# A two-layer attention ranker: a new order of stages in each block's period, and second-layer keys laid out by transfers

## What was changed

- PE's and ScalarE's order within a block's period is changed: the attend of unit 2b-1 (first layer) and the second layer's scores of unit 2b-2 stand ahead of the block's first-layer projection; batches stand ahead of scores of unit 2b; the second layer's scores of unit 2b-1 stand ahead of the second place of batches. VectorE's logit and batches move likewise.
- The second layer's keys of even units go from PSUM to a new tile kt2 in one ScalarE write, and from there to k_diag2 in four transfers; odd units keep the four writes.
- y2, the first layer's output, has three buffers instead of two.

```diff
+            def spread_keys2(u):
+                if u > 0:
+                    sp.wait_ge(scores_out, NTH[1, u - 1] + 1)
+                sp.wait_ge(bank_drained, USE["k", 1, u] + 1)
+                sp.sem_inc(sp_gate, 1)
+                for h in range(HEADS):
+                    r = slice(h * ATT, (h + 1) * ATT)
+                    sp.dma_start(k_diag2[r, h, :], kt2[r, :]).then_inc(k2_spread, DMA)
...
+                if a_unit(2 * b):
+                    spread_keys2(2 * b)
                 if a_unit(2 * b - 1):
                     spread_probs(1, 2 * b - 1)
...
+                elif u % 2 == 0:
+                    pe.wait_ge(k2_spread, (u // 2 + 1) * HEADS * DMA)
                 pe.wait_ge(bank_drained, USE["q", n, u] + 1)
...
             for b in range(BLOCKS + 2):
+                if a_unit(2 * b - 1):
+                    attend(0, 2 * b - 1)
+                if b < BLOCKS and a_unit(2 * b - 2):
+                    scores(1, 2 * b - 2)
                 if a_block(b):
                     project1(b)
-                if a_unit(2 * b - 2) and a_block(b):
-                    scores(1, 2 * b - 2)
                 if a_unit(2 * b - 3):
                     attend(1, 2 * b - 3)
-                if a_unit(2 * b - 1):
-                    attend(0, 2 * b - 1)
-                if a_block(b):
-                    scores(0, 2 * b)
                 if b == BLOCKS:
                     scores(1, 2 * b - 2)
                 for w in FILLS.get((b, 0), ()):
                     batch(w)
+                if a_block(b):
+                    scores(0, 2 * b)
                 if a_unit(2 * b - 1):
                     project2(2 * b - 1)
...
                 if a_unit(2 * b - 2):
                     attend(1, 2 * b - 2)
+                if a_unit(2 * b - 1):
+                    scores(1, 2 * b - 1)
                 for w in FILLS.get((b, 1), ()):
                     batch(w)
-                if a_unit(2 * b - 1):
-                    scores(1, 2 * b - 1)
                 if a_block(b):
                     attend(0, 2 * b)
...
-                for h in range(HEADS):
-                    r = slice(h * ATT, (h + 1) * ATT)
-                    last = nc.scalar.activation(k_diag2[r, h, :], bank(("k", 1, u))[r, :], ACT.Identity,
-                                                bias=bias[r, 5:6])
-                last.then_inc(bank_drained, 1)
+                if u % 2 == 0:
+
+                    if u > 0:
+                        act.wait_ge(k2_spread, u // 2 * HEADS * DMA)
+                    nc.scalar.activation(kt2[:, :], bank(("k", 1, u))[:, :], ACT.Identity,
+                                         bias=bias[:, 5:6]).then_inc(bank_drained, 1)
+                else:
+                    for h in range(HEADS):
+                        r = slice(h * ATT, (h + 1) * ATT)
+                        last = nc.scalar.activation(k_diag2[r, h, :], bank(("k", 1, u))[r, :], ACT.Identity,
+                                                    bias=bias[r, 5:6])
+                    last.then_inc(bank_drained, 1)
...
             for b in range(BLOCKS + 2):
+                if a_unit(2 * b - 1):
+                    relu(0, 2 * b - 1)
+                if a_block(b):
+                    first_keys(b)
+                if b < BLOCKS and a_unit(2 * b - 2):
+                    exponential(1, 2 * b - 2)
                 if a_block(b):
                     first_layer(b)
-                if a_unit(2 * b - 2) and a_block(b):
-                    exponential(1, 2 * b - 2)
                 if a_unit(2 * b - 3):
                     relu(1, 2 * b - 3)
-                if a_unit(2 * b - 1):
-                    relu(0, 2 * b - 1)
...
-                if a_unit(2 * b - 1):
-                    exponential(1, 2 * b - 1)
                 if b + 1 in PRODUCT:
                     bags(b + 1)
                 if a_block(b + 1):
                     fields(b + 1)
+                if a_unit(2 * b - 1):
+                    exponential(1, 2 * b - 1)
                 if a_unit(2 * b):
                     second_layer(2 * b)
...
-                if a_unit(2 * b - 2):
-                    shift(1, 2 * b - 2)
                 if a_block(b + 1):
                     scale(b + 1, 0)
                 if a_unit(2 * b - 2):
+                    shift(1, 2 * b - 2)
                     normalise(1, 2 * b - 2)
-                if a_block(b):
-                    shift(0, 2 * b)
                 if a_unit(2 * b - 3):
                     logit(2 * b - 3)
                 if a_block(b):
-                    normalise(0, 2 * b)
+                    shift(0, 2 * b)
                 for w in FILLS.get((b, 1), ()):
                     batch(w)
                 if a_block(b):
+                    normalise(0, 2 * b)
                     shift(0, 2 * b + 1)
```

More of the change, by code:

```diff
@@ L200, in build @@
         y1 = sb("y1", [P, COLS])
-        y2 = [sb(f"y2_{b}", [P, COLS]) for b in range(2)]
+        y2 = [sb(f"y2_{b}", [P, COLS]) for b in range(3)]
         qt1 = [sb(f"qt1_{b}", [P, COLS]) for b in range(2)]
         qt2 = sb("qt2", [P, COLS])
+        kt2 = sb("kt2", [P, COLS])
         kt1 = sb("kt1", [P, 2, COLS])
@@ L251, in build @@
         k_spread = sem("k_spread")
+        k2_spread = sem("k2_spread")
         residual_out = sem("residual_out")
@@ L466, in project2 @@
             def project2(u):
-                y = y2[u % 2]
+                y = y2[u % 3]
                 pe.wait_ge(relu_done[0], u + 1)
@@ L504, in attend @@
                     pe.sem_inc(pe_gate, 1)
-                    nc.tensor.matmul(to[:, :], w2[:, 3, :], y2[u % 2][:, :], start=True, stop=False)
+                    nc.tensor.matmul(to[:, :], w2[:, 3, :], y2[u % 3][:, :], start=True, stop=False)
                 pe.wait_ge(bank_drained, USE["v", n, u] + 1)
@@ L608, in fields, with first_keys @@
                 nc.scalar.activation(by_key(y1)[:, :, 0:GATHERED], y, ACT.Copy).then_inc(bank_drained, 1)
-            def first_layer(b):
+            def first_keys(b):
                 act.wait_ge(bank_filled, USE["k", 0, 2 * b + 1] + 1)
@@ L617, in first_layer @@
                                          bias=bias[:, 1:2]).then_inc(bank_drained, 1)
+            def first_layer(b):
                 act.wait_ge(bank_filled, USE["q", 0, 2 * b + 1] + 1)
@@ L654, in relu @@
                 act.wait_ge(o_out[n], u + 1)
-                if u >= 2:
-                    act.wait_ge((o_out[1], logit_done)[n], u - 1)
-                nc.scalar.activation((y2, z)[n][u % 2][:, :], (ps_o1[u % 2], ps_o2)[n][:, :], ACT.Relu,
+                if n == 0 and u >= 3:
+                    act.wait_ge(o_out[1], u - 2)
+                if n == 1 and u >= 2:
+                    act.wait_ge(logit_done, u - 1)
+                nc.scalar.activation((y2[u % 3], z[u % 2])[n][:, :], (ps_o1[u % 2], ps_o2)[n][:, :], ACT.Relu,
                                      bias=out_bias[:, n:n + 1]).then_inc(relu_done[n], 1)
```

## What the kernel has to compute

```python
def _attn_block(y, QW, Qb, KW, Kb, VW, Vb, RW, Rb):
    b, f, _ = y.shape
    Q = (y @ QW.T + Qb).reshape(b, f, HEADS, ATT)
    K = (y @ KW.T + Kb).reshape(b, f, HEADS, ATT)
    V = (y @ VW.T + Vb).reshape(b, f, HEADS, ATT)
    Res = y @ RW.T + Rb
    scores = jnp.einsum('bqhd,bkhd->bhqk', Q, K)
    A = jax.nn.softmax(scores, axis=-1)
    O = jnp.einsum('bhqk,bkhd->bqhd', A, V).reshape(b, f, HD)
    return jax.nn.relu(O + Res)
...
y = jnp.concatenate([onehot_fields, mh_fields, ctns_fields], axis=1)
y = _attn_block(y, QW1, Qb1, KW1, Kb1, VW1, Vb1, RW1, Rb1)
y = _attn_block(y, QW2, Qb2, KW2, Kb2, VW2, Vb2, RW2, Rb2)
flat = y.reshape(y.shape[0], -1)
out = jax.nn.sigmoid(flat @ logitW.T + logitb)
```

## The kernel as it stood

| | before |
|---|---|
| time, median of 3 runs (lowest to highest) | 1059.04 us (1047.11 to 1075.13) |
| the profiled execution: its time, its span | 1053.99 us, 1051.7 us |
| PE busy | 885.1 us (84%) |
| VectorE (DVE) busy | 799.3 us (76%) |
| GpSimd (POOL) busy | 685.2 us (65%) |
| ScalarE (ACT) busy | 606.2 us (58%) |
| granted TensorE clock, mean share of full speed | 0.968 |

### Its profile

The page is one execution under the profiler, slowest core; times in us unless marked ns, Lnnn a source line. Parts: engine busy times, 40 slices in busy tenths (PEclk is TensorE's granted clock), DMA queues, the critical chain, the costliest instruction groups (busy, mean ns, idle before and its releaser), DMA issues.

```text
span 1051.7 us, 35521 instructions
## 1 busy us (share of the span) xinstructions
PE 885.1 (84%) x14992; PEld 632.3 (60%) x14992; DVE 799.3 (76%) x1354; ACT 606.2 (58%) x1071; POOL 685.2 (65%) x664
## 2 busy tenths in 40 slices
PE   5579988988988889988898798879888988988974
PEld 5457655755656565766565576556656655655743
DVE  7477787788787858778768868876787888688563
ACT  2154676666565646566655646665564666666652
POOL 6777777777777757757777775777677577710000
PEclk9988999999999989999999999999999999999997
DMA  9242343435334333333335333343433334332220
GB/s 207 70 66 66 67 87 86 89 79 85 68 87 79 86 69 74 81 64 83 87 77 95 79 68 69 77 100 77 82 73 84 68 77 87 78 68 57 52 47 21
DMA packets 56323, 81.88 MB, mean 78 GB/s; under 512 B 22184, under 2 KB 22696, under 8 KB 56168
## 3 DMA queue, kind: packets, MB, share of 16 engines
q1 hardware_dynamic: 33304, 54.61, 18.1%
q0 software_dynamic: 21120, 21.67, 17.0%
q10 hardware_dynamic: 1744, 3.35, 1.0%
HBM read 29.21 MB, written 0.00 MB: 28 GB/s over the span
## 4 chain that ended last, share of the span: by engine, by line
PE 37%; DVE 28%; DMA 11%; issue 10%; SPq 8%; ACT 5%; ACTq 1%
DMA k_diag<-kt 8%; PE bank L399 7%; PE ps_s L492 7%; SPq L311 5%; PE bank L472 5%; PE bank L385 5%; PE ps_o L513 4%; DVE probs L804 4%; DVE row_sum L800 3%; DVE row_max L789 3%; SPq L320 3%; DVE turned L811 2%; DMA table<-in_table 2%; DVE rows L756 2%; PE bank L478 2%
## 5 line engine op out<-in xcount | busy, mean ns | idle before, releaser
L367 POOL DMA_INDIRECT rows<-in_xx,idx_all x660 | 685.0, 1038 | 239.7 <-issue 198.1
L789 DVE TENSOR_REDUCE row_max<-ps_s 128x16 f32<-128x512 f32 x128 | 86.9, 679 | 187.8 <-PE ps_s L492 179.2
L492 PE MATMUL ps_s<-k_diag,qt 128*32 128x128 f32 x4096 | 142.7, 281 | 44.4 <-DMA k_diag<-kt 44.3
L637 ACT ACTIVATE k_diag<-bank,bias 32x512 f32<-32x512 f32 x256 | 172.9, 676 | 11.4 <-PE bank L472 9.0
L651 ACT ACTIVATE probs<-probs 128x512 f32<-128x512 f32 x128 | 80.7, 630 | 168.8 <-DVE probs L793 152.1
L513 PE MATMUL ps_o<-at_diag,v 128*32 128x128 f32 x4096 | 136.2, 280 | 43.2 <-issue 43.0
L513 PEld LDWEIGHTS ps_o<-at_diag,v 128*32 128x32 f32 x4096 | 112.1, 112 | 96.4 <-issue 96.2
L492 PEld LDWEIGHTS ps_s<-k_diag,qt 128*32 128x32 f32 x4096 | 109.4, 112 | 82.3 <-issue 75.9
L594 ACT ACTIVATE weight<-bank 128x392 f32<-128x392 f32 x192 | 83.6, 496 | 103.8 <-PE bank L385 94.7
L472 PE MATMUL bank<-y,w 128*128 128x512 f32 x256 | 130.4, 633 | 0.9 <-ACT y L657 0.9
L385 PE MATMUL bank<-chunk_hot,place_hot 64*128 64x98 f32 x1536 | 115.1, 302 | 14.8 <-DVE chunk_hot L747 9.3
(11 more groups left out here) (64 smaller groups left out, 1039.9 us busy)
## 6 DMA issues: line engine op xcount, KB each, us to landing
at_diag<-turned SPq DMA_DIRECT2D x512, 64.0 KB
k_diag<-kt SPq DMA_DIRECT2D x128, 128.0 KB
rows<-in_xx,idx_all POOLq DMA_INDIRECT x660
table<-in_table ACTq DMA_DIRECT2D x7, 448.0 KB, 14.9
ctns_b<-in_ctns SPq DMA_DIRECT2D x16, 160.0 KB
x_all<-in_x SPq DMA_DIRECT2D x1, 330.0 KB, 6.0
idx_all<-in_idx SPq DMA_DIRECT2D x1, 310.0 KB, 5.1
w<-in_w SPq DMA_DIRECT2D x2, 128.0 KB, 5.5
```

The costliest lines, as they stand in the source:

```text
L367: pool.indirect_dma_start(rows[b % ROW_BUFS][:, t, :], None, a["xx"], bass.IndirectOffsetOnAxis(ap=idx_all[:, at:at + 1].bitcast(U32), axi ...
L492: last = nc.tensor.matmul(ps_s[j * FIELDS:(j + 1) * FIELDS, g * HD:(g + 1) * HD], queries[:, own], keys[:, :, own], start=True, stop=True, ...
L637: last = nc.scalar.activation(k_diag2[r, h, :], bank(("k", 1, u))[r, :], ACT.Identity, bias=bias[r, 5:6])
L789: nc.vector.tensor_reduce(row_max[k % 2][:, :], by_key(ps_s), AX.X, ALU.max).then_inc(max_done, 1)
```

## Timing with the edit

The edit cost 9.5% of the run time.

| | before | after |
|---|---|---|
| time, median of 4 runs (lowest to highest) | 1060.55 us (1047.11 to 1075.13) | 1156.97 us (1153.26 to 1157.91) |
| span of the profiled execution | 1051.7 us | 1154.8 us |
| PE busy | 885.1 us (84%) | 920.8 us (80%) |
| VectorE busy | 799.3 us (76%) | 803.6 us (70%) |
| ScalarE busy | 606.2 us (58%) | 552.8 us (48%) |

The kernel became slower: the ratio of after to before is 1.0955, with a 95% interval of 1.0903 to 1.1007. The ratio leaves out executions over 1.5% above the fastest of their kernel, so it is not the quotient of the two medians.

What follows compares the result with a forecast made beforehand. Bound by no single engine but by each of 32 blocks' loop in PE's fixed order. Per block 4.0 us later, part given back, at most 2 left, 0.65 taken: 21 us slower, 1080 us, range 1036 to 1118 at 8 in 10.

Steps and rivals of the forecast that it cites:

- The second layer's scores start about where they were: First unit's second-layer scores on PE: key write 0.7 us plus transfer 4.9 us, start near 599.0 against 598.56 before.
- The 4.9: Time in us from a written key tile to scores, taken from the probabilities' transfer of the same size (613.64 to 618.51).
- The first layer's scores start 4.0 us later: Scores 1.08, key product about 1.1, key copies 1.27, then 7.44 us to first-layer scores: about 609.9, not 605.92.
- About 2 us are given back: Behind first-layer scores: a batch of 1.99 us runs in the wait; in softmax-bound blocks some 1.4 us of logit likewise.
- I take 0.65 us a block: Net loss taken per block, 21 us in all, where the sum left at most 2 us a block, 64 us.
- blocks whose later part PE fills: Blocks with PE filling their later part were to hide some of the at most 2 us lost per block.
- The other side, VectorE fed better (1033 us): Filled transfer waits and earlier second-unit scores save a seventh of VectorE's 179.2 us wait; faster by over 2% had 0.29.

## Looking back

### Why the prediction was wrong: right about the path, wrong about what is given back

The forecast was 1080 us, with a range up to 1118; the kernel took 1156.97. Its direction and its mechanism held, its size did not.

The main cause of the outcome: on PE, which runs in program order, the second layer's scores now wait for a transfer and stand ahead of the first layer's projection, so the first layer's keys are made, copied and transferred only after that wait. PE's waits for keys grew from 44.3 to 124.9 us. With that one call moved behind the projection again, and the rest of the change kept, they were 18.5 us and the kernel took 1069.13 us, not 1156.97.

The forecast followed one block: 4.0 us are lost up to the first layer's scores, about 2 are given back behind them, and the 2 that are left shrink to 0.65 us a block. The means over blocks 1 to 30 of the traces before and after judge each step:

- **The second layer's scores start about where they were: right.** The forecast had them 5.6 us after the start of the key write (5.17 before), with 4.9 us of that from a written key tile to scores. Measured are 5.65 us (5.33 before) and 4.97, with single blocks from 4.0 to 7.3. The 4.9 were in part luck: they came from a transfer of probabilities whose product stood directly behind other work on PE, so that row bounds the transfer only from above.
- **The first layer's scores start 4.0 us later: nearly right, with the clock left out.** From the start of the second layer's key write to the first layer's scores, 11.30 us became 15.76, 4.46 more. From the second layer's scores to the end of the first layer's key copies the forecast added up 3.45 us; it took 4.39. With products that nobody uses put into PE's waits (idle products) it took 3.50, so the lower granted clock behind these waits accounts for about 0.9 us. Half a microsecond came back on the way from the copies to the first layer's scores, 6.21 us before and 5.71 after.
- **About 2 us are given back: mis-sized.** From the first layer's scores to the next block's key write, 19.42 us became 18.05: 1.37 given back. So the full sum would have been 3.09 us a block (4.46 less 1.37), where the forecast had at most 2.
- **The step that failed most: "I take 0.65 us a block", where its own sum said at most 2.** The reason given was that blocks whose later part PE fills (the ones followed by a table product) would hide some of the delay. They hid nothing. In these blocks the part from the scores of the first layer's second unit to the next block's second-layer scores, which holds the table product, took 19.88 us before and 20.04 after, while the part ahead of it grew from 12.63 to 16.86. Their period grew from 32.51 to 36.91 us, by 4.40; that of the other blocks from 29.68 to 32.02, by 2.34. The mean loss was 3.09 us a block.
- **Why these blocks lose more is only in part known.** With the new order alone, ScalarE writing all keys, their period had already grown by 1.24 us, and that of the others had shrunk by 0.26. The transfers then added 3.16 and 2.60 us. Which piece of the new order costs them the 1.24 was not tried.
- **What the clock cost in all.** PE's busy time rose from 885.1 to 920.8 us for the same products. With idle products put into its waits for keys, and the transfers kept, the time fell from 1156.97 to 1134.86 us: 22.1 us of the loss of 96 went back, net of what the idle products themselves cost.
- **The other side, VectorE fed better (1033 us): did not come.** VectorE's wait for scores went from 179.2 to 159.7 us, but 130.7 us of waiting for exponentials stood beside it, against 24.8 before; ScalarE's exponential of the second layer's odd units now comes behind the table product's copies. That wait is not the main cost: in the new order with ScalarE writing all keys it was 124.0 us, and the kernel took 1068.15 us.

Neither part of the change is this dear alone. Beside a kernel before of 1054.35 us on the same chip, the new order alone adds 13.8 us and the transfers alone, in the old order, 43.7; both together add 102.6 with the first runs' median of after. So some 45 us come only from the two together. The transfers alone lose, too, though ScalarE copies the first layer's keys 1.9 us sooner: SyncE, with eight other issues of some 0.6 us in front, comes to their transfer 2.3 us later after the copy than before. Whether that queue is all of those 43.7 us was not tried.

### What to carry to other kernels

Before a copy by an engine is replaced by a transfer, look at what stands behind its consumer in the consumer's program order. Here PE handed the wait for the transfer on to everything behind it, and as a second transfer hung on that, the two latencies added up. Put work that doesn't need the transfer, and above all the work that feeds the next transfer, between the issue and the wait. When a sum says "at most", cut it only by a row that shows slack; here the later part that PE fills kept its length and took up none of the delay.

### What the runs showed of the hardware that was not expected

The granted clock can fall behind a wait of a few microseconds. Two stretches of the changed kernel hold the second layer's scores and the projection behind them, in two neighbouring blocks. Each line gives the length, the busy time of PE, PE's weight loads, VectorE, ScalarE and GpSimd, the granted clock, the DMA share and GB/s:

```profile
587.90:591.80 3.90, 3.84 (x57) 2.61 (x57) 2.76 (x4) 1.62 (x3) 3.11 (x3) 1.00 0.46 77
619.90:625.80 5.90, 5.82 (x57) 3.80 (x57) 1.38 (x2) 1.80 (x4) 4.38 (x6) 0.64 0.24 54
```

The scores at the start of the two stretches:

```profile
587.96 1.08 PE L507 MATMUL ps_s<-k_diag,qt 128*32 128x128 f32 x32 [2.42 <-DMA k_diag<-kt]
...
619.98 1.94 PE L507 MATMUL ps_s<-k_diag,qt 128*32 128x128 f32 x32 [4.18 <-DMA k_diag<-kt]
```

The same 57 products took PE 3.84 us at a granted clock of 1.00, behind a wait of 2.42 us, and 5.82 us at a mean of 0.64, behind 4.18 us. The Trainium skill, on the page "TensorE: Matmul & The Clock Gate", section "Part 1: The HAM clock gate (the "warmup" mystery)", says that the array's clock has two levels, 1.2 and 2.4 GHz, and falls to the lower one when PE has been idle; the trace agrees, with the scores at 1.08 us in the first stretch and 1.94 in the second, and 0.64 as a mean over both levels.

From the end of the last of its four issues to the second layer's scores, a group of key transfers took 2.35 us in the mean over blocks 1 to 30 of the changed kernel, and from 1.55 to 4.55 us in single blocks. In two such blocks, with 2.0 us (585.99 to 587.96) and 3.7 us (650.62 to 654.33), the windows from the written tile to the scores show these DMA shares:

```profile
583.50:588.00 4.50, 2.08 (x45) 1.72 (x45) 4.43 (x9) 1.97 (x4) 3.33 (x4) 1.00 0.37 99
...
648.20:654.40 6.20, 1.86 (x43) 1.46 (x45) 4.20 (x9) 1.83 (x3) 4.67 (x6) 1.00 0.50 124
```

The longer one had the busier DMA engines, 0.50 beside 0.37. Over the 30 blocks the two rise together, with a correlation of 0.73. The Trainium skill, on the page "Trainium Kernel Development and Optimization", section "Key Constraints", says that transfers issued by SyncE, ScalarE and GpSimd run on the same 16 engines and interleave. The trace fits that, with GpSimd's gathers running in both windows, but no run here took them away.
